# Token tiles routed in groups of 2, 3 and 3, the first mix ahead of the modulation's rows, scatters spread over steps

### What is the reference?

```python
x_cat = jnp.roll(x, -shift_len, axis=1)                       # shift_len = T / 2
x_shift = jnp.einsum('btd,ed->bte', x_cat, W_shift) * g + x * (1.0 - g)
x_norm = (x_shift - mu) * jax.lax.rsqrt(var + LN_EPS) * ln_gamma + ln_beta
k, v = x_norm @ W_key.T, x_norm @ W_value.T
wkv = jnp.exp(-u * jax.nn.sigmoid(k)) * v
state = state * w + wkv_t                                      # a scan over T
output = jnp.einsum('bts,ds->btd', states, W_output)
# experts, on the modulated layer norm of x + gate * output
probs = softmax(x @ router_w); weights, idx = top_k(probs, 2); weights /= weights.sum()
out = sum over the two chosen experts of weight * (silu(x @ gate_w[e]) * (x @ up_w[e])) @ down_w[e]
```

### What was edited?

`GROUPS` becomes (0,2), (2,3), (5,3), so `choose` runs in steps 6, 9 and 12 and `place` in 7, 10 and 13 (before: 6, 8, 10, 12 and 7, 9, 11, 13). In `choose` and in `new_pages` a few operations are merged. The scatters, which went tile by tile in steps 8, 9, 10 and on, are issued as a list: two ahead of the roots of step 8, four behind them, two behind those of step 9, and the other 24 after the last step. On TensorE the first mix no longer has both halves of the modulation's rows ahead of it; each half follows a mix, the gates are repeated in step 3 rather than 1 and the shifts in step 3 rather than 2, and the router's products of a tile move ahead of the attention and the key and value products of their step. VectorE and ScalarE follow this order. In the retention stage the four gathers of tile 2 go together behind `add_joined(1)`.

```diff
--- before.py
+++ after.py
@@ -289,11 +289,13 @@
 
-    H2, GT = J // 2, 2 * B
-    GROUPS = ((0, 2), (2, 2), (4, 2), (6, 2))
+    H2, GT = J // 2, 3 * B
+    GROUPS = ((0, 2), (2, 3), (5, 3))
     G = len(GROUPS)
...
     CHOOSE, PLACE = 5, 6
+    ROUND_TO_P = float(3 * 2 ** 22 * P)
+    AHEAD_OF_ROOTS, BEHIND_ROOTS = {8: 2}, {8: 4, 9: 2}
     END = J + 5
@@ -331,7 +333,6 @@
     m.slots(["index"], [GT, 8], 2, U32)
-    m.slots(["place"], [GT, 2], 2)
     m.slots(["lead", "lead_th"], [GT], 2)
@@ -344,7 +345,7 @@
     m.slots(["limit", "offset"], [E], 2)
-    m.add("pages", [E], I32)
+    m.add("pages", [E])
     for name in ("grown", "reach", "ahead", "further", "worth"):
@@ -400,6 +401,7 @@
     def over_tiles(ap, n=GT): return ap.unsqueeze(1).to_broadcast([P, n, E])
+    def both_chosen(g): return lay0["chosen"][:, :, GROUPS[g][0] * B:GROUPS[g][0] * B + wide(g), :]
     def chosen(k, g): return lay0["chosen"][:, k, GROUPS[g][0] * B:GROUPS[g][0] * B + wide(g), :]
@@ -476,16 +478,17 @@
 
-        def scattered_at(t): return LAST[group(t)] + PLACE + 1 + t - GROUPS[group(t)][0]
-
-        def scatter(t):
-            pool.wait_ge(slots_out.sem, slots_out.now(group(t)))
-            if t == 0:
-                pool.wait_ge(zeroed, 16)
-            for b in range(B):
-                for k in range(2):
-                    nc.gpsimd.indirect_dma_start(slot_in, bass.IndirectOffsetOnAxis(ap=keep["slot"][:, k, t, b:b + 1], axis=0),
-                                                 m["h"][:, t, b, :], None).then_inc(scattered, 16)
+        rows_left = [(t, b, k) for t in range(J) for b in range(B) for k in range(2)]
+
+        def scatter(n):
+            for _ in range(n):
+                t, b, k = rows_left.pop(0)
+                if b == 0 and k == 0 and t == GROUPS[group(t)][0]:
+                    pool.wait_ge(slots_out.sem, slots_out.now(group(t)))
+                    if t == 0:
+                        pool.wait_ge(zeroed, 16)
+                nc.gpsimd.indirect_dma_start(slot_in, bass.IndirectOffsetOnAxis(ap=keep["slot"][:, k, t, b:b + 1], axis=0),
+                                             m["h"][:, t, b, :], None).then_inc(scattered, 16)
         nc.gpsimd.memset(keep["neg_half"][:], -0.5)
@@ -502,18 +505,18 @@
                                 base=-1, channel_multiplier=-1).then_inc(ready, 1)
-        for t in range(H2):
+        for t in range(H2 - 1):
             rsqrt(t, "x", x_var, x_rstd)
         for k in range(END + 1):
+            scatter(AHEAD_OF_ROOTS.get(k, 0))
             if 0 <= k - 1 < J:
                 rsqrt(k - 1, "mix", mix_var, mix_rstd)
+            if k == 1:
+                rsqrt(H2 - 1, "x", x_var, x_rstd)
             if 0 <= k - 3 < J:
                 rsqrt(k - 3, "res", res_var, res_rstd)
-            for t in range(J):
-                if scattered_at(t) == k:
-                    scatter(t)
-        for t in (t for t in range(J) if scattered_at(t) > END):
-            scatter(t)
+            scatter(BEHIND_ROOTS.get(k, 0))
+        scatter(len(rows_left))
 
@@ -649,7 +652,7 @@
             s, n = g % 2, wide(g)
-            best, index, place = (m[x][s][:, 0:n] for x in ("best", "index", "place"))
+            best, index = (m[x][s][:, 0:n] for x in ("best", "index"))
             member, earlier = m["member"][s][:, 0:n], m["earlier"][s][:, 0:n]
@@ -662,10 +665,8 @@
             v.sem_inc(scores_in.sem, 1)
-            step(nc.vector.tensor_copy(place, index[:, :, 0:2]))
-            for k in range(2):
-                last = nc.vector.tensor_tensor(chosen(k, g), over_tiles(m["iota"][:], n), place[:, :, k:k + 1].to_broadcast([P, n, E]), ALU.is_equal)
-            step(last)
+            step(nc.vector.tensor_tensor(both_chosen(g), m["iota"][:].unsqueeze(1).unsqueeze(1).to_broadcast([P, 2, n, E]),
+                                         index[:, :, 0:2].rearrange("p n k -> p k n").unsqueeze(3).to_broadcast([P, 2, n, E]), ALU.is_equal))
             step(nc.vector.tensor_tensor(member, chosen(0, g), chosen(1, g), ALU.add))
@@ -679,11 +680,10 @@
             v.wait_ge(counts.sem, counts.now(g))
-            step(nc.vector.tensor_scalar(m["pages"][:], CNT, float(P - 1), None, ALU.add))
-            step(nc.vector.tensor_scalar(m["pages"][:], m["pages"][:], -P, None, ALU.bitwise_and))
-            step(nc.vector.tensor_copy(limit[1 - s][:], m["pages"][:]))
-            nc.vector.tensor_tensor(m["reach"][:], limit[1 - s][:], offset[s][:], ALU.add)
-            step(nc.vector.tensor_tensor(m["grown"][:], limit[1 - s][:], limit[s][:], ALU.subtract))
+            step(nc.vector.tensor_scalar(m["pages"][:], CNT, (P - 1) / 2, ROUND_TO_P, ALU.add, ALU.add))
+            nc.vector.tensor_scalar(limit[1 - s][:], m["pages"][:], ROUND_TO_P, None, ALU.subtract)
+            nc.vector.scalar_tensor_tensor(m["reach"][:], m["pages"][:], ROUND_TO_P, offset[s][:], ALU.subtract, ALU.add)
+            step(nc.vector.scalar_tensor_tensor(m["grown"][:], m["pages"][:], ROUND_TO_P, limit[s][:], ALU.subtract, ALU.subtract))
             step(nc.vector.tensor_tensor_scan(m["ends"][:, g, :], m["ones"][:, 0:E], m["grown"][:],
@@ -729,16 +729,11 @@
         columns(0)
+        normalized(0)
         moments_of_x(1)
-        normalized(0)
         input_weights()
...
         moments_of_x(2)
-        moments_of_x(3)
-        normalized(2)
-        normalized(3)
-        finish_rows(0)
-        constants()
         for k in range(END + 1):
@@ -746,7 +741,9 @@
                 moments_of_mixed(k - 1)
-            if k == 2:
+            if k == 1:
+                normalized(2)
+            if k == 3:
                 output_weights()
@@ -756,6 +753,12 @@
                 weighted_value(k - 2)
+            if k == 1:
+                moments_of_x(3)
+            if k == 2:
+                normalized(3)
+                finish_rows(0)
+                constants()
             if k - PLACE in LAST:
@@ -785,8 +788,8 @@
     def scalar(act, between):
-        def copy_rows(l):
-            for n in range(2):
+        def copy_rows(l, numbers=(0, 1)):
+            for n in numbers:
                 act.wait_ge(rows_done, 2 * l + n + 1)
@@ -856,23 +859,26 @@
         for k in range(END + 1):
-            if 0 <= k < H2:
-                features(k)
             if k == 0:
-                copy_rows(0)
-            if k == 2:
+                features(0)
+            if k == 3:
                 keep_wide(range(0, B))
-            if k == 3:
-                keep_wide(range(B, 2 * B))
             if 0 <= k - 2 < J:
                 mixed_features(k - 2)
+                if k == 3:
+                    keep_wide(range(B, 2 * B))
+                    features(k)
                 key_tanh(k - 2)
...
                 key_exp(k - 2)
+            if k in (1, 2):
+                features(k)
             if 0 <= k - 1 < J:
                 mixed_normalized(k - 1)
+            if k in (1, 2):
+                copy_rows(0, (k - 1,))
             if k - CHOOSE in LAST:
@@ -921,10 +927,10 @@
 
-        def mod_rows(l):
+        def mod_rows(l, numbers=(0, 1)):
             parts = (((0, 2 * D, 4 * D),), ((0, 4 * D, 6 * D),)) if l == 0 else (((0, 0, 2 * D),), ((0, 2 * D, 3 * D), (D, 5 * D, 6 * D)))
-            for n, part in enumerate(parts):
-                for at, i0, i1 in part:
+            for n in numbers:
+                for at, i0, i1 in parts[n]:
                     for k in range(KC):
@@ -1042,32 +1048,36 @@
                 turn_wkv(k - 3)
-            if k < H2:
-                turn_x(k)
             if k == 0:
-                pe.wait_ge(wmod_in[1], 16)
-                mod_rows(0)
+                turn_x(0)
             if k == 1:
                 pe.wait_ge(w0_ready, 1)
+            if k == 3:
+                repeat_gates()
             if 0 <= k - 2 < J:
...
                 positions(LAST.index(k - PLACE))
-            if k == 1:
-                repeat_gates()
-            if k == 2:
+            if k == 3:
                 repeat_shifts()
+            if 0 <= k - 5 < J:
+                router(k - 5)
+            if k == 3:
+                turn_x(k)
+                key_value(k - 2)
             if 0 <= k - 3 < J:
                 attention(k - 3)
-            if 0 <= k - 2 < J:
+            if 0 <= k - 2 < J and k != 3:
                 key_value(k - 2)
-            if 0 <= k - 4 < J - 1:
-                turn_h(k - 4)
-            if 0 <= k - 5 < J:
-                router(k - 5)
-            if k - 4 == J - 1:
+            if k in (1, 2):
+                turn_x(k)
+            if k in (1, 2):
+                if k == 1:
+                    pe.wait_ge(wmod_in[1], 16)
+                mod_rows(0, (k - 1,))
+            if 0 <= k - 4 < J:
                 turn_h(k - 4)
@@ -1682,11 +1692,10 @@
         add_joined(0)
-        all_stored(pool, passed.pages_by(2))
-        gather(2, [0, 1])
         layer_norm(0)
         add_joined(1)
-        gather(2, [2, 3])
+        all_stored(pool, passed.pages_by(2))
```

(1 more changed line is left out.)

### What does the profiler show before the change?

How to read it: one execution, slowest core, us unless ns; L and a number is a source line. 1 busy time by engine, 2 the same in 40 slices (tenths; PEclk the granted TensorE clock), 3 DMA queues, 4 the chain that set the end, 5 groups by cost and what they waited for, 6 DMA issues and landing times. The chain is left out here.

```text
span 636.2 us, 10071 instructions
## 1 busy us (share of the span) xinstructions
PE 561.0 (88%) x3360; PEld 474.8 (75%) x3360; DVE 386.2 (61%) x1086; ACT 261.2 (41%) x609; POOL 285.8 (45%) x337
## 2 busy tenths in 40 slices
PE   2997886555999999999999999749999999999996
PEld 2476774524888878888888888638888888888885
DVE  3826688851344756887887887423375686575532
ACT  1363422003667655454454544223543433323331
POOL 2202216671004667889888663303343434343422
PEclk9988995575999999999999999868999999999998
DMA  8969501133576641320220220010200200010110
GB/s 253 251 183 313 199 1 67 66 108 113 160 205 197 205 131 45 84 59 26 83 63 12 57 56 2 1 25 18 33 18 9 35 12 1 1 34 1 34 35 33
DMA packets 81234, 51.39 MB, mean 81 GB/s; under 512 B 52384, under 2 KB 77216, under 8 KB 81056
## 3 DMA queue, kind: packets, MB, share of 16 engines
q1 hardware_dynamic: 76496, 41.59, 24.3%
q0 software_dynamic: 3072, 8.39, 4.3%
q10 hardware_dynamic: 1616, 0.78, 0.5%
HBM read 32.12 MB, written 18.61 MB: 80 GB/s over the span
## 5 line engine op out<-in xcount | busy, mean ns | idle before, releaser
L1316 POOL TENSOR_TENSOR mlp_h_lo<-mlp_hid,mlp_h_hi 128x512 fp32r<-128x512 f32 (+1 forms) x48 | 63.8, 1329 | 129.1 <-ACT mlp_h_hi L1483 129.1
L1632 POOL DMA_INDIRECT ret_y<-slot_out,slot x32 | 33.1, 1033 | 59.8 <-DMA slot_out<-front_yout 52.0
L1483 ACT CAST mlp_h_hi<-mlp_hid 128x512 fp32r<-128x512 f32 (+1 forms) x48 | 29.8, 620 | 45.7 <-DVE mlp_hid L1389 25.4
L1391 DVE SCALAR_TENSOR_TENSOR mlp_hid<-bank,mlp_s_in,mlp_sil 128x512 f32<-128x512 f32 (+1 forms) x24 | 18.1, 752 | 42.4 <-ACT mlp_sil L1475 42.4
L1099 PE MATMUL bank<-w_exp,front_e_f 128*128 x188 | 42.0, 348 | 0.1
L769 DVE TENSOR_TENSOR front_e_hid<-front_e_silu,bank 128x96 f32<-128x96 f32 x47 | 11.9, 253 | 49.6 <-ACT front_e_silu L890 49.2
L1389 DVE TENSOR_TENSOR mlp_hid<-mlp_sil,bank 128x512 f32<-128x512 f32 (+1 forms) x24 | 16.5, 687 | 40.2 <-ACT mlp_sil L1475 40.2
L109 PE MATMUL bank<-mlp_f_hi,w_mlp_hi 128*128 128x512 f32 x88 | 36.3, 412 | 2.8 <-DVE mlp_f_lo L1365 2.8
L109 PE MATMUL bank<-w_qkvg_hi,ret_f_hi 128*128 128x512 f32 x96 | 38.2, 398 | 0.0
L109 PE MATMUL bank<-w_qkvg_hi,ret_f_lo 128*128 128x512 f32 x96 | 37.5, 390 | 0.0
L109 PE MATMUL bank<-w_qkvg_lo,ret_f_hi 128*128 128x512 f32 x96 | 37.4, 390 | 0.0
(11 more groups left out here) (280 smaller groups left out, 1712.8 us busy)
## 6 DMA issues: line engine op xcount, KB each, us to landing
slot_in<-front_zeros SPq DMA_DIRECT2D x1, 6016.0 KB, 20.8
front_xin<-slot_in SPq DMA_DIRECT2D x47, 128.0 KB, 2.3
slot_out<-front_yout SPq DMA_DIRECT2D x47, 128.0 KB, 2.3
ret_rope<-in_rope SPq DMA_DIRECT2D x8, 512.0 KB
x<-in_x SPq DMA_DIRECT2D x8, 256.0 KB, 8.1
out<-x SPq DMA_DIRECT2D x8, 256.0 KB, 2.3
w_exp<-in_w_gate SPq DMA_DIRECT2D x8, 192.0 KB, 4.3
w_exp<-in_w_up SPq DMA_DIRECT2D x8, 192.0 KB, 4.4
```

Source lines behind the costliest of these rows:

```text
L1316: nc.gpsimd.tensor_tensor(m["h"][1][part, j, :], m["hid"][g % 2][part, :], f32(m["h"][0][part, j, :]), ALU.subtract).then_inc(h_lo.sem, 1)
L1391: nc.vector.scalar_tensor_tensor(hid, up, m["s_in"][part, 1, j:j + 1], sil, ALU.mult, ALU.mult).then_inc(prod.sem, 1)
L1483: nc.scalar.copy(m["h"][0][hidden(j), j, :], m["hid"][g % 2][hidden(j), :]).then_inc(h_hi.sem, 1)
L1632: nc.gpsimd.indirect_dma_start(y_of(t)[:, k, b, :], None, slot_out[0:passed.pages_by(t) * P, :], bass.IndirectOffsetOnAxis(ap=keep["slot"] ...
```

### How long did it take before?

| what | us |
|---|---|
| time, median of 3 runs | 637.5 |
| time, lowest and highest | 632.28, 638.29 |
| the profiled execution, its own time | 637.92 |
| its span | 636.2 |
| TensorE busy | 561.0 (88%) |
| VectorE busy | 386.2 (61%) |
| ScalarE busy | 261.2 (41%) |
| GpSimd busy | 285.8 (45%) |

### What was predicted before the run?

The start of GpSimd's last 24 scatters was taken to bound the touched stretch. Terms 2.6 - 2.7 + 3.5 + 2 = 5.4 us, taken as 4 for idle time regained, gave 641.5 us, range 635 to 648.

### What happened to the run time?

The kernel now needs 1.1% more time.

The changed kernel takes 642.82 us (median of 4 runs, 642.41 to 644.18) against 634.89 us before in the same session (median of 4, 632.05 to 638.29): ratio 1.0108, 95% interval 1.0072 to 1.0144. It is slower by about 1.1%, and the interval lies on both sides of 1%. The profiled execution took 644.18 us with a span of 642.5 us, against 637.92 and 636.2 before.

The account below looks back on a forecast made before the run.

Parts of the forecast that it names:

- The run of the last 24 scatters sets when the experts start: GpSimd's 24 back-to-back token-row scatters, 115.23 to 145.93 us before; TensorE idles 13.03 us until the first expert page.
- The group of three delays the second group's slots: Placement moves behind attention's eighth add; slots come at about 117.9 us, 2.6 us later than the run's start at 115.23.
- choosing less in step 8: Choosing for the second group, which held VectorE some 3.5 us, leaves step 8 and gives about 2.7 us back.
- The router's products ahead of key and value: Router's products, 0.96 us a step, leave the shadow of a wait and stand on the loop: some 3.5 us lost.
- TensorE waits for the finished rows: At the start, TensorE waits at the gates for the modulation rows' copy and finish, 4 us; estimated loss 2 us.
- Some of it comes back where TensorE has idle time: Part of the summed 5.4 us loss is absorbed by TensorE's idle time, so 4 us is taken.
- The way to the other side: Strongest counter-case: start gains 1.5 us, router finds idle time, kernel takes 636 us; no chance of its own given.

### Why the prediction came out: right in direction and time, wrong in the size of the start

The forecast was 641.5 us with a range of 635 to 648, and slower more likely than faster; the change takes 642.82, ratio 1.0108. "Slower by over 1%" had 0.35 and "within 1%" 0.57. The interval of the ratio, 1.0072 to 1.0144, doesn't settle which of the two came.

That the time came so near is in part luck. The forecast was a loss of 4 us on 637.5 us, a median of three runs of the kernel before; with a fourth run it is 634.89, and the loss 7.9 us. Against the 31 later runs (636.9) it is 5.9.

**The main cause of the slower time is TensorE's wait at the repeat of the modulation gates in step 3.** The change spreads the modulation's rows over two steps, so their second half ends at 33.4 us. ScalarE's copy and VectorE's finish then run until 38.1, and the gates' products stand ahead of the next mix in TensorE's order: it is idle for 4.57 us, and the work behind runs at the lower level of its clock, 1.2 GHz. With the gates' products moved behind that mix and nothing else changed, the kernel took 637.15 us, against 642.82 with the change and 636.9 for the kernel before it.

Point by point. The marks are the transposes of wkv on TensorE, one in each step from step 3 on; the run is that of the last 24 scatters of rows to the experts; the first page is the first one that the experts load.

- *The run of the last 24 scatters sets when the experts start, and the rest shifts with it.* Right. The run takes 30.44 us (30.70 before) and starts 7.37 us later, the first page comes 7.06 us later, and the span is 6.3 us longer.
- *The group of three delays the second group's slots behind the eighth add of attention, 2.6 us, and choosing less in step 8 gives 2.7 back.* The mechanism was right and the net nearly so. With the groups alone changed, the second to the eighth transpose of wkv took 2.77 us less, and the way from there to the run, with a wait of 3.35 us for the slots, 3.68 more; the run started 0.57 us later, with the second transpose 0.34 sooner. What I hadn't seen is the retention stage: a tile of a larger group needs more stored pages (35 and not 31). With the groups alone the kernel took 639.97 us against 636.9; in its trace the gather of tile 2 waits 4.14 us with a layer norm behind it, and the stretch behind the first page is 2.2 us longer. The full change has that gather later in GpSimd's order, and its own stretch behind the first page isn't longer (485.8 us against 486.6).
- *The router's products ahead of key and value are on the loop, 3.5 us spread over four steps.* Right in sign, and the size isn't refuted: with them back behind the key and value products the kernel took 640.59 us, 2.2 less than with the change, with overlapping intervals, and the run of scatters started 4.1 us sooner, counted from the second transpose of wkv. The spread was wrong: only 0.8 us came by the seventh transpose, the rest in the last steps, at the lower clock, where the router's eight products ahead of the last attention take 1.87 us instead of 0.96.
- *TensorE waits for the finished rows, 2 us lost by the fourth step.* The mechanism was right, and the forecast end of the rows (34.6 us) 1.2 us late. The size was off by more than a factor of two: the second transpose of wkv came 4.69 us later, and with the gates' products later it came 4.3 to 6.1 us sooner than with the change in two kernels. I counted idle time against the sooner first mix and left out what idle time does to the clock. From 38 to 46 us the granted clock is 0.50, and the gates' products take 3.77 us for 1.99. Of the 6.5 us by which this step is longer than with the gates later, 4.0 are idle time and 2.5 the slower work. The Trainium skill, "TensorE: Matmul & The Clock Gate", section "HAM oscillation — how this bites in real kernels", says that a wait between bursts of matmuls, if it is long enough, throttles the engine again and the next burst starts cold; this trace agrees, with 4.57 us idle and 0.50 behind it.
- *Some of it comes back where TensorE has idle time: 5.4 us summed, 4 taken.* Not borne out: the traces differ by 7.06 us at the first page, more than the sum. The second to the eighth transpose do take 1.61 us less than before, but the choosing that leaves step 8 was already in the sum with 2.7.
- *The way to the other side: the start really gains 1.5 us.* Not shown. With the gates' products later, the second transpose of wkv came at 49.32 and 51.09 us in two kernels, against 50.72 before. The kernel wasn't faster for it, as 637.15 us and 636.9 show.

What stays open: the time of four groups against three in the repaired order (636.39 and 637.15 us) is under the noise, and the choice between them was not tried with more runs. The terms don't add up to the 7.06 us either: what gives back the difference, the merged operations of choosing and placing for one, was not tried alone. Nor was the two scatters' place ahead of the roots of step 8. In the trace the mix root behind them starts 0.21 us after they end, and 0.09 us after its moments are in.

### What carries over to other kernels?

When a producer is moved later to let a loop start sooner, find its first consumer in the order of the engine that bounds the loop and move it as well: here one product placed ahead of a mix that didn't need it cost more than the sooner start gave. Price a long wait on TensorE as the idle time plus what the work behind it loses at the lower clock: here 4.0 us and 2.5 us. And when groups of a pipeline are made larger, look for every later stage that waits "until the group is done": here a gather in the stage behind the experts waited 4.14 us for such a group when the groups alone were changed. One trace of each kernel is not enough to price a microsecond or two: the same opening reached the same mark 1.8 us apart in two of them.

### What did the runs show of the hardware that I hadn't expected?

The lower clock isn't only a matter of long waits. In the kernel with the later gates TensorE was busy 3.54 of 4 us from 38 to 42 and 3.90 of 4 from 42 to 46, with no wait over 0.83 us between 33.7 and 46.4, and the granted clock still fell in the second of these stretches (0.69 there, then 0.50 from 46 to 50). In the kernel before the clock also falls while TensorE is busy:

```profile
30.00:34.00 4.00, 3.84 (x17) 3.08 (x16) 0.53 (x5) 2.32 (x6) 0.89 (x2) 0.58 0.59 124
34.00:38.00 4.00, 4.00 (x20) 2.87 (x19) 1.25 (x7) 2.41 (x6) 0.16 (x1) 0.99 0.48 105
```

What both have just ahead is the repeat of gates, products with only 2 rows of weights, and in the later-gates kernel that of the shifts too. But these products don't always come with a fall: in the changed kernel the shifts' stand at 47.11 us, and the granted clock is 1.00 from 46 to 54. Nor does it fall at a fixed place: in the kernel with four groups and the later gates, whose opening is the same, the shifts' products themselves already took 3.53 us. What the clock answers to here was not tried.
